# Routing's end: the zero stores shared by two engines, and a shorter table of weight places

**Profile.** The page is one execution under the profiler, slowest core; times in us unless marked ns, Lnnn a source line. Parts: engine busy times, 40 slices in busy tenths (PEclk is TensorE's granted clock), DMA queues, the critical chain, the costliest instruction groups (busy, mean ns, idle before and its releaser), DMA issues.

```text
span 1165.9 us, 22393 instructions
## 1 busy us (share of the span) xinstructions
PE 1001.4 (86%) x7332; PEld 805.0 (69%) x7332; DVE 684.1 (59%) x1612; ACT 435.4 (37%) x900; POOL 326.6 (28%) x238
## 2 busy tenths in 40 slices
PE   7489979998379999999999999499799999685764
PEld 6368867777268888888888888255466666564533
DVE  0466636667754444444444444498589888454556
ACT  1135555564012222222222221144577667253314
POOL 0000000212442624246331500460444444121104
PEclk9789989999689999999999999799799999796977
DMA  7401144322255234143130000263011111200243
GB/s 275 152 27 53 46 147 150 97 87 71 99 170 190 75 113 152 45 150 139 47 138 28 28 28 19 86 187 97 29 42 41 33 35 41 89 4 32 88 156 111
DMA packets 68780, 104.85 MB, mean 90 GB/s; under 512 B 15093, under 2 KB 53717, under 8 KB 66365
## 3 DMA queue, kind: packets, MB, share of 16 engines
q1 hardware_dynamic: 52189, 55.50, 15.4%
q0 software_dynamic: 5904, 34.61, 8.2%
q10 hardware_dynamic: 10608, 13.68, 3.2%
HBM read 74.60 MB, written 30.41 MB: 90 GB/s over the span
## 4 chain that ended last, share of the span: by engine, by line
PE 64%; DVE 17%; issue 7%; DMA 5%; ACT 4%; POOL 1%; DVEq 0%; SPq 0%; ACTq 0%; POOLq 0%
PE psum L1765 20%; PE psum L1780 10%; PE psum L1618 6%; PE psum L1855 4%; PE psum L1773 3%; DVE work L1359 2%; PE psum L1880 1%; DMA h_scratch<-wexp 1%; PE psum L1893 1%; PE psum L1682 1%; PE psum L1993 1%; PE psum L1935 1%; DVE work L1067 1%; DVE work L1066 1%; DMA wexp<-in_w_qkvf 1%
## 5 line engine op out<-in xcount | busy, mean ns | idle before, releaser
L1251 DVE TENSOR_TENSOR work<-work,psum 128x512 f32<-128x512 f32 x86 | 59.2, 688 | 213.9 <-ACT work L747 213.9
L1765 PE MATMUL psum<-w_high,xT_high 128*128 x344 | 139.4, 405 | 1.1 <-DVE xT_low L1245 1.1
L1765 PE MATMUL psum<-w_low,xT_high 128*128 x344 | 135.2, 393 | 0.0
L1765 PE MATMUL psum<-w_high,xT_low 128*128 x344 | 134.7, 392 | 0.0
L747 ACT ACTIVATE work<-psum 128x512 f32<-128x512 f32 x86 | 51.6, 600 | 206.9 <-PE psum L1765 206.9
L1780 PE MATMUL psum<-w_high,hidT_high 128*128 x344 | 103.6, 301 | 0.6 <-DVE hidT_low L1258 0.6
L1780 PE MATMUL psum<-w_high,hidT_low 128*128 x344 | 96.0, 279 | 0.0
L1780 PE MATMUL psum<-w_low,hidT_high 128*128 x344 | 96.0, 279 | 0.0
L550 POOL TENSOR_TENSOR w_low<-big,w_high 128x6144 fp32r<-128x6144 f32 x7 | 94.2, 13460 | 0.6
L548 POOL CAST w_high<-big 128x6144 fp32r<-128x6144 f32 x7 | 37.3, 5325 | 188.0 <-PE psum L1780 178.2
L1765 PEld LDWEIGHTS psum<-w_low,xT_high 128*128 128x128 f32 x344 | 64.8, 189 | 14.8
(11 more groups left out here) (294 smaller groups left out, 2279.0 us busy)
## 6 DMA issues: line engine op xcount, KB each, us to landing
big<-in_w_gu POOLq DMA_DIRECT2D x7, 2048.0 KB, 8.1
work<-v_scratch SPq DMA_DIRECT2D x32, 256.0 KB
big<-in_w_down POOLq DMA_DIRECT2D x7, 1024.0 KB, 11.0
work<-slot_in_scratch SPq DMA_DIRECT2D x43, 128.0 KB, 2.0
slot_out_scratch<-work ACTq DMA_DIRECT2D x43, 128.0 KB, 1.7
v_scratch<-work SPq DMA_DIRECT2D x18, 256.0 KB, 2.0
work<-in_rope SPq DMA_DIRECT2D x18, 192.0 KB, 2.4
work<-in_patches SPq DMA_DIRECT2D x4, 768.0 KB, 7.5
```

What stands on the lines that cost most here:

```text
L1251: nc.vector.tensor_tensor(hid[:, s, :], sil[:, s, :], psum[:, 2 * s + 1, :], ALU.mult).then_inc(S("hid_ready"), 1)
L1765: m = nc.tensor.matmul(psum[:, 2 * half + a, :], f32r(x_[:, s, k, :]), f32r(w_[:, ds(at + k * 2 * F + a * F + half * 512, 512)]), start=(k ...
```

**Starting point.**

| what | value |
|---|---|
| median of 3 runs | 1166.39 us (1163.44 to 1167.92) |
| span of the profiled execution | 1165.9 us |
| TensorE matmul busy | 1001.4 us, 86% of the span |
| VectorE, ScalarE, GpSimd busy | 684.1, 435.4, 326.6 us |
| the longest chain: TensorE, VectorE, issue, DMA | 64%, 17%, 7%, 5% of the span |
| TensorE between its routing matmuls and the first tile's transposes | idle for 15.0 us |
| granted clock, 311 to 331.6 us | 0.50 |
| scatters (line 526), us to landing, min/median/max | 2.4/2.7/5.7 |
| pad_tab (line 1200) written | begins at 310.97 us, takes 0.15 us |

**Computes.**

```python
gate_probs = jax.nn.softmax(x @ w_gate, axis=-1)
topk_vals, topk_idx = jax.lax.top_k(gate_probs, K)          # K = 2 of E = 8
masked = jnp.sum(jax.nn.one_hot(topk_idx, E) * topk_vals[..., None], axis=-2)
gate_probs = masked / jnp.maximum(jnp.sum(masked, axis=-1, keepdims=True), EPS)
gu = jnp.einsum('bsd,edh->ebsh', x, w_gate_up)              # D = 256, F = 1024
g, u = jnp.split(gu, 2, axis=-1)
expert_out = jnp.einsum('ebsf,efd->ebsd', silu(g) * u, w_down)
return jnp.einsum('bse,ebsd->bsd', gate_probs, expert_out)
```

**Patch.** Experts 0 to 3 have their zeros stored from SyncE's queue as before, and experts 4 to 7 from ScalarE's. Both wait for the same table of row counts. The weights' place of a tile was built in VectorE by nine instructions (a running comparison with each expert number); it is now the lowest bit of the number in the table's first row, times the width of a place, in two instructions. The values of the tables stay the same.

```diff
--- before.py
+++ after.py
@@ -417,7 +417,7 @@
                 sp.dma_start(vrest[:, s, :], v0_d[b * SEQ + P:b * SEQ + P + KR, :].unsqueeze(0).to_broadcast([CH0, KR, INNER])).then_inc(S(f"v0_ld{s}"), 16)
 
             sp.wait_ge(S("dve_did"), DID["pads_ready"])
-            for e in range(EXPERTS):
+            for e in range(EXPERTS // 2):
                 end = sp.value_load(pad_tab[0:1, e:e + 1], min_val=e * REGION, max_val=e * REGION + ROWS)
                 sp.dma_start(xs_d[ds(end, P), :], zeros[:, :]).then_inc(S("zero_st"), 16)
             for r in range(RING):
@@ -728,6 +728,10 @@
             keep_x2T(IMAGES, 7)
             act.wait_ge(S("dve_did"), DID["gmix_ready"])
             nc.scalar.activation(gmix, gmix, ACT.Exp).then_inc(S("act_did"), 1)
+            act.wait_ge(S("dve_did"), DID["pads_ready"])
+            for e in range(EXPERTS // 2, EXPERTS):
+                end = act.value_load(pad_tab[0:1, e:e + 1], min_val=e * REGION, max_val=e * REGION + ROWS)
+                act.dma_start(xs_d[ds(end, P), :], zeros[:, :]).then_inc(S("zero_st"), 16)
 
             act.sem_inc(S("xsT_ready"), 2)
             act.sem_inc(S("sil_ready"), 2)
@@ -1219,12 +1223,8 @@
             step(nc.vector.tensor_scalar(ej2, ej, float(REGION), None, ALU.mult))
             step(nc.vector.scalar_tensor_tensor(out=moe_tab[:, 2, :], in0=fromj[0:1, :], scalar=float(P), in1=ej2[0:1, :], op0=ALU.mult, op1=ALU.add))
 
-            step(nc.vector.tensor_scalar(ej2, ej, 1.0, None, ALU.is_ge))
-            for e in range(2, EXPERTS):
-                step(nc.vector.scalar_tensor_tensor(out=ej2, in0=ej, scalar=float(e), in1=ej2, op0=ALU.is_ge,
-                                                    op1=ALU.add if e % 2 else ALU.subtract, **({} if e % 2 else {"reverse1": True})))
-            step(nc.vector.tensor_scalar(ej2, ej2, -float(EXPW), float(EXPW), ALU.mult, ALU.add))
-            step(nc.vector.tensor_copy(moe_tab[:, 1, :], ej2[0:1, :]))
+            step(nc.vector.tensor_scalar(moe_tab[:, 1, :], moe_tab[:, 0, :], 1, None, ALU.bitwise_and))
+            step(nc.vector.tensor_scalar(moe_tab[:, 1, :], moe_tab[:, 1, :], float(EXPW), None, ALU.mult))
             step(nc.vector.tensor_scalar(end_tab[:, :], endf[0:1, :], 2.0, 2.0, ALU.mult, ALU.add))
             dve.sem_inc(S("dve_did"), 1)
 
```

**Effect.** New time over old: 0.9968, so close to no change.

| | median | lowest to highest |
|---|---|---|
| before, 13 executions | 1167.62 us | 1163.44 to 1169.11 |
| after, 13 executions | 1163.93 us | 1159.79 to 1168.43 |

The ratio is 0.9968, with a 95% interval of 0.9956 to 0.9980: about 3.7 us less (2.3 to 5.1). Measured a second time, beside other executions of the kernel before, the changed kernel had a ratio of 0.9959 (0.9942 to 0.9976). So it is faster, clear of noise, and by less than half a percent.

The account below looks back on a forecast made before the run. SyncE's eight zero stores were taken to bound the first tile; halving them (about 3 us) with the shorter table takes about 4.6 us off ahead of the first tile's low part, giving 1161.8 us (0.4% faster), range 1159.0 to 1165.0.

Parts of the forecast that it names:

- SyncE's row of eight zero stores: Ahead of the first expert tile: SyncE's chain ends last, its eight stores taking about 1.2 us each, 312.20 to 320.98 us.
- The shorter table: VectorE's tables ready at about 317.2 us instead of 318.8; halving the stores without it would give about 3 us.
- The stores' share of the sum: With four stores on each queue, the first tile's load is issued at about 318.3 us, 4.9 us earlier.
- The fourth store: SyncE's last store after the change, issued at about 315.8 us; ScalarE should need about the same for its four.
- The stores were to land after 1.8 us: SyncE's last zero store, issued at about 315.8 us, lands at 317.6, nearly together with the last scatter at about 317.8.
- the last condition: Stores, last scatter and tables end nearly together, at 317.6, 317.8 and 317.2 us; the first load follows at about 318.3.
- VectorE's splits: Two weight splits take 4.49 us, about 317.4 to 321.9; the first tile's low part follows at about 321.9 instead of 326.50.
- Little is given back: Behind the first tile TensorE is busy at clock 1.00 from 336 to 700 us, so the whole schedule moves forward.
- The fear that ScalarE's stores would hold up the scatters: Last scatters land after 5.7 us instead of 2.7, only about 2 us gained; a clock fall behind 700 us gives 1168 us.

**Why the prediction was right, and what it had wrong.**

The change made the kernel about 3.7 us faster, 0.32% (0.20 to 0.44), and the prediction was 4.6 us, 0.4%, within the half percent that it called likeliest. The median of 1163.93 us lies 2.1 above the 1161.8 that it named, inside its range of 1159.0 to 1165.0; 1.2 of the 2.1 are the kernel before, whose median was 1167.62 over thirteen executions and 1166.39 over the three that the forecast set out from. The main cause is the one it named: SyncE's row of eight zero stores, about 1.2 us each, ended last of all that the first expert tile waits for (SyncE waited 1.2 us for them, and for no scatter). With four of them on ScalarE's queue the first load of a tile is issued 8.4 us after the row counts are written instead of 12.25, so that the first expert matmul comes 3.9 us earlier (14.0 us after the write, not 17.9).

- *The stores are the path, and their number is their cost.* Shown. With eight more stores the kernel took 0.83% longer, 9.7 us, and with the same bytes in twice as many stores 0.99% longer. The Trainium skill says of this (DMA: Bandwidth & Descriptors, Issuing engines are not separate DMA queues) that starting transfers from several engines saves only the sequencer's time to initiate them, "which is usually small relative to the DMA itself". The runs agree with the first half. The second doesn't hold here: a store to an address read from a table took SyncE 1.2 us on average, and landed 1.8 us after its issue, and eight stood in a row.
- *The shorter table gives something only because the stores moved.* Shown. The prediction said that the table was long done before the last store, and that without it halving the stores would give about 3 us. The table alone changed nothing (ratio 1.0000, 0.9986 to 1.0013); the stores alone took 3.1 us off the way to the first expert matmul, and with both it was 3.9.
- *The stores' share of the sum was a size too large.* This is the step that was off: the first load was to come 4.9 us earlier, and it came 3.9 us earlier. Three terms were too short.
  - The fourth store was to be issued 3.6 us after the first, by the mean of all eight. It was issued 4.0 us after. Almost none of this comes from ScalarE: in the kernel before, too, the fourth store came 3.9 us after the first (312.2 to 316.1), and only the last four lay closer, 1.09 us apart.
  - The stores were to land after 1.8 us; they took 2.2. This goes with the second queue and not with the scatters, which run beside the first stores in every kernel: in the three profiles with full stores on SyncE alone and all ahead of the first load the first four landed after 1.7 to 2.1 us, and in the seven with stores on ScalarE too SyncE's landed after 2.1 to 2.7.
  - The load was to be issued 0.5 us behind the last condition (317.8 to 318.3). From the last landing to the load it took 0.9 us, before and after. (Of these three shortfalls 0.2 us doesn't count, as the stores were reckoned to land that much ahead of the last scatter.)
- *VectorE's splits were to be the last to end before the first tile's low part.* VectorE forms the low part of the first expert's weights (two splits of it) before it comes to the first tile, and the prediction had it end last. Wrong by a little, and from the same step: the load came 1 us later than reckoned, so VectorE was idle for 0.79 us before the low part. The low part began 0.7 us later than reckoned (11.7 us after the write of the row counts, not 10.9), and by as much the gain at the first expert matmul, 3.9 us, falls short of the 4.6 forecast. With only two stores ahead of the first load both ended together, and the low part began 10.8 us after the write.
- *Little is given back.* Shown: from the first expert matmul to the last it was 406.8 us before and after, TensorE at a granted clock of 1.00 in the middle of it. The fear that ScalarE's stores would hold up the scatters came to little: the last scatter landed 2.7 us after its issue instead of 2.5, and with six stores on ScalarE the first load, which the last scatter then set, came 0.1 us later than with none.

**What to carry to other kernels.**

Where an engine issues a row of small transfers to addresses that it reads from a table, count issues and not bytes; ask first which of them the next step really needs (here the first two tiles need two of the eight), and only then share the rest out. Where several conditions end within a microsecond of each other, take each part of a change away by itself: a part that is worth nothing alone (the short table, ratio 1.0000) can be worth most of its time once another has moved (1.4 of its 1.6 us with only two stores ahead of the first load). And for a gain of a few microseconds in a kernel whose executions scatter by ten, measure the stretch between two events that the change lies between, and keep the total as a check. Look behind the second event too: moving TensorE's register reads ahead took 1.4 us off the stretch, and 0.5 to 0.6 us were left by the first tile's second product.

**What was not expected of the hardware.**

One of the kernels had eight small VectorE steps moved behind the first tile's first hidden half, into the time in which GpSimd prepares the weights of expert 1. There a VectorE instruction on 128 x 8 values, 0.16 us long in its old place, took 5.28 us when GpSimd's cast over 128 x 6144 values was running, and one on 128 x 36 values, 0.20 us before, took 12.51 us beside GpSimd's subtraction; both ended within 0.1 us of GpSimd's instruction. The two that were held take two inputs from SBUF. A third such step ran in its 0.46 us: it began at 334.59 us, between GpSimd's two instructions (334.54 and 334.62). A reduction after it, with one input, was not held up by the subtraction (0.45 us), and in the same kernel with the steps in their old place a step with one input from SBUF and one from PSUM took its 0.69 us at 330.39, in the middle of the cast (329.63 to 334.96). The Trainium skill has this (SBUF — State Buffer, Who interferes with whom): a VectorE instruction with two SBUF inputs contends with a GpSimd instruction that reads SBUF, and the one that starts later waits until the other has ended. The trace agrees for the two steps that were held. That the subtraction, which began 0.03 us after the third step, waited for it isn't seen: it lasted 13.40 us, where the seven of the changed kernel lasted 13.47 on average. The eight steps moved by some 7.7 us (the first from 321.62 to 329.28), and this cost the kernel about 17 us: 1.0106 against 0.9956 times the kernel before.
